# Small layers of a four-layer attention kernel: a third PSUM bank in turns, and a group's heads in another bank

**Profile.** The page is one execution under the profiler, slowest core; times in us unless marked ns, Lnnn a source line. Parts: engine busy times, 40 slices in busy tenths (PEclk is TensorE's granted clock), DMA queues, the critical chain, the costliest instruction groups (busy, mean ns, idle before and its releaser), DMA issues.

```text
span 2462.2 us, 47083 instructions
## 1 busy us (share of the span) xinstructions
PE 2249.7 (91%) x16926; PEld 1402.8 (57%) x16926; DVE 1825.3 (74%) x4358; ACT 1191.0 (48%) x2557; POOL 792.7 (32%) x796
## 2 busy tenths in 40 slices
PE   4888988899999999999999898888888899999997
PEld 2455655666655555555555454555555566666666
DVE  2677777886677777777777677878788887777774
ACT  2666666554333333333333335556566655555553
POOL 5211111104456666565756563111111111111000
PEclk6899999999999999999999999999999999999998
DMA  2452222210001011011110123232223332233210
GB/s 78 142 165 52 62 69 69 69 33 35 27 22 48 22 48 44 26 53 35 51 35 35 59 52 124 68 107 75 71 68 79 79 78 79 79 80 80 71 33 3
DMA packets 55475, 154.07 MB, mean 63 GB/s; under 512 B 12700, under 2 KB 17764, under 8 KB 52684
## 3 DMA queue, kind: packets, MB, share of 16 engines
q1 hardware_dynamic: 55244, 151.06, 21.6%
HBM read 123.76 MB, written 27.06 MB: 61 GB/s over the span
## 4 chain that ended last, share of the span: by engine, by line
PE 65%; DVE 20%; issue 7%; ACT 5%; POOL 2%; DMA 1%; DVEq 0%; SPq 0%; ACTq 0%; POOLq 0%
PE bank L972 9%; PE bank L1021 9%; DVE mxp L1708 7%; PE bank L924 7%; PE bank L1000 6%; PE bank L979 4%; PE bank L852 4%; PE bank L794 4%; PE bank L922 3%; PE bank L693 2%; PE bank L818 2%; DVE early L1704 2%; PE bank L666 2%; PE bank L977 1%; DVE x L1594 1%
## 5 line engine op out<-in xcount | busy, mean ns | idle before, releaser
L1261 ACT ACTIVATE P<-bank 128x400 f32<-128x400 f32 x1304 | 643.5, 505 | 800.9 <-PE bank L979 572.4
L1708 DVE TENSOR_REDUCE mxp<-bank 100x1 f32<-100x482 f32 x1152 | 746.1, 655 | 298.2 <-PE bank L924 152.6
L924 PE MATMUL bank<-KS,qreg 97*128 97x482 bf16 x1152 | 433.9, 377 | 73.9 <-DVE mxp L1708 58.1
L633 POOL TENSOR_TENSOR accP<-accP,P 128x400 f32<-128x400 f32 x352 | 366.9, 1042 | 330.6 <-ACT P L1249 199.0
L979 PE MATMUL bank<-qreg,KS 128*128 128x200 bf16 x2304 | 392.3, 251 | 10.6 <-ACT qreg L1278 7.4
L1704 DVE CUSTOM_DVE_ANT_0 early<-bank,early 100x482 f32<-100x482 f32 x384 | 245.8, 656 | 94.8 <-PE bank L924 88.3
L1021 PE MATMUL bank<-P,vreg 128*128 128x400 f32 x768 | 312.6, 502 | 0.8 <-ACT P L1249 0.8
L979 PEld LDWEIGHTS bank<-qreg,KS 128*128 128x128 bf16 x2304 | 218.3, 100 | 161.4 <-issue 32.0
L1249 ACT ACTIVATE P<-P 128x400 f32<-128x400 f32 x232 | 124.5, 537 | 381.1 <-DVE P L1733 368.2
L1000 PE MATMUL bank<-P,vreg 128*32 128x300 f32 (+1 forms) x4608 | 269.2, 341 | 2.9 <-ACT P L1261 0.6
L535 POOL TENSOR_TENSOR rstd_S<-rstd_S,half_power 100x1 f32<-100x1 f32 x32 | 17.6, 550 | 670.2 <-DVE rstd_S L1338 670.1
(11 more groups left out here) (237 smaller groups left out, 3453.1 us busy)
## 6 DMA issues: line engine op xcount, KB each, us to landing
KS<-scratch_k SPq DMA_DIRECT2D x288, 90.4 KB
KS<-scratch_odd SPq DMA_DIRECT2D x288, 90.4 KB
ctxT<-in_ctxT SPq DMA_DIRECT2D x31, 768.0 KB, 4.6
scratch_k<-kpreg SPq DMA_DIRECT2D x12, 1084.5 KB, 4.7
scratch_odd<-kpreg SPq DMA_DIRECT2D x12, 1084.5 KB, 4.9
switch_w<-in_swq SPq DMA_DIRECT2D x8, 1280.0 KB, 6.2
switch_w<-in_swv SPq DMA_DIRECT2D x8, 1280.0 KB, 5.7
vreg<-in_ctxN SPq DMA_DIRECT2D x8, 768.0 KB, 4.2
```

What stands on the lines that cost most here:

```text
L633: pool.tensor_tensor(dst, dst, src, ALU.add).then_inc(*did("p_added", s, g, c))
L924: mm = pe.matmul(dst, qreg[0:BIAS_ROW + 1, t % 2, own], KS[0:BIAS_ROW + 1, h // 2, cols], start=True, stop=True)
L1261: act.activation(P[0:CW, n, :], bank[c % 2][0:CW, 0:GW], ACT.Exp).then_inc(*did("exp", s, g, c))
L1708: V_.reduce_max(mxp[:, GH * g + i, ch:ch + 1], src, AX).then_inc(*did("max_chunk", t, n))
```

**Timings so far.**

| what | value |
|---|---|
| time, median of 3 runs (lowest to highest) | 2461.34 us (2460.5 to 2464.89) |
| the profiled execution: time, span | 2464.05 us, 2462.2 us |
| TensorE matmul (PE) busy | 2249.7 us, 91% |
| TensorE weight load (PEld) busy | 1402.8 us, 57% |
| VectorE (DVE) busy | 1825.3 us, 74% |
| ScalarE (ACT) busy | 1191.0 us, 48% |
| GpSimd (POOL) busy | 792.7 us, 32% |
| chain that ended last | PE 65%, DVE 20%, issue 7%, ACT 5% |

**Computes.**

```python
q, k, v = heads(norm(x) @ Wq + bq), heads(ctx @ Wk + bk), heads(ctx @ Wv + bv)
scores = einsum("bhnd,bhmd->bhnm", q, k) * scale
attn   = softmax(scores, axis=-1)
out    = einsum("bhnm,bhmd->bhnd", attn, v)
x = x + merge(out) @ Wo + bo
x = x + ffn_l(norm(x))
```

**Change tried.** In the small layers, banks 2, 3 and 5 are given out in turns to the products of the maxima and to the rows of shifts (one turn for every product, one for each row); a table made ahead, `TENANTS`, says which bank each takes and whose reading of it must be waited for. Layer 1 and the first slot of layer 2 keep two banks for the products and bank 5 for the shifts. A group's heads go to columns 400 to 436 of bank 4, behind the weighed values, instead of bank 5; ScalarE copies them to SBUF (a part of `qt_odd`), where VectorE reads them at the end of a slot. TensorE makes the heads at step 5 of a group instead of step 7, and the first weighed values of a group at step 7 instead of step 6, after ScalarE's copy of the heads.

```diff
@@ -105,6 +105,34 @@
 KEYED = [t for t in range(SLOTS) if layer(t) != 1]
+def tenants():
+    place, turn, last = {}, 0, {}
+    for t in range(SLOTS):
+        two = layer(t) == 1 or t == 2 * B
+        turn = 0 if two else turn
+        for n in range(STEPS):
+            if n % CT == 2:
+                s, g = (t, n // CT - 1) if n >= CT else (t - 1, GROUPS - 1)
+                if s >= 0 and layer(s) != 1:
+                    b = 5 if two else (2, 3, 5)[turn % 3]
+                    place["shift", s, g] = b, ("heads", s - 1, GROUPS - 2 + g) if s == 2 * B and g < 2 else last.get(b)
+                    last[b] = "shift", s, g
+                    turn += 1
+            b = 2 + n % 2 if two else (2, 3, 5)[turn % 3]
+            place["max", t, n] = b, last.get(b)
+            last[b] = "max", t, n
+            turn += 1
+    b = (2, 3, 5)[turn % 3]
+    place["shift", SLOTS - 1, GROUPS - 1] = b, last[b]
+    return place
+TENANTS = tenants()
 def last_values(s):
@@ -362,9 +390,10 @@
         as_bf16 = [bank[i][:, :].bitcast(BF16) for i in range(8)]
-        heads_ps = bank[5][0:T, 0:H * VW]
         wide_ps, sums_ps = bank[5][:, 0:2 * T], bank[5][:, 2 * T:4 * T]
-        shift_small = as_bf16[5][STACK:ROWS, 400:400 + GW]
+        heads_ps = bank[4][0:T, GW:GW + GH * VW]
+        heads_in = qt_odd[0:T, 1280:1280 + H * VW]
         def unit_ps(*key):
             return bank[st.bank_of(*key)]
@@ -893,6 +922,10 @@
                                    start=(c == 0), stop=(c == 2))
                 mm.then_inc(*filled("y1", p))
+            def read(held):
+                return seen({"max": "max_chunk", "shift": "shift", "heads": "oT"}[held[0]], *held[1:])
             def max_scores(t, n):
                 g, k = divmod(n, GH * NCH)
                 i, ch = divmod(k, NCH)
@@ -912,10 +945,11 @@
                             pe.wait_ge(*seen("q_ones", t))
                 if k == 0 and l != 1:
                     pe.wait_ge(*seen(f"ks_in{g}", t))
-                if (t, n) >= (0, 2):
-                    pe.wait_ge(*seen("max_chunk", t - (n < 2), (n - 2) % STEPS))
-
-                dst = bank[2 + n % 2][:, 0:CH]
+                at, held = TENANTS["max", t, n]
+                if held:
+                    pe.wait_ge(*read(held))
+                dst = bank[at][:, 0:CH]
                 own = slice(h * T, h * T + 128)
                 cols = slice(ch * CH, (ch + 1) * CH)
                 if l == 1:
@@ -927,14 +961,10 @@
             def shift_T(t, g):
-                if g == 1:
-
-                    if t and layer(t - 1) != 1:
-                        pe.wait_ge(*seen("heads_taken", t - 1))
-                    elif t:
-                        pe.wait_ge(*seen("oT", t - 1, GROUPS - 1))
-                elif layer(t if g else t - 1) == 1 and (t, g) != (B, 0):
-                    pe.wait_ge(*(seen("oT", t, g - 2) if g else seen("oT", t - 1, GROUPS - 2)))
+                if (t, g) == (B, 1):
+                    pe.wait_ge(*seen("shift", B - 1, GROUPS - 1))
+                elif layer(t) == 1 and (t, g) != (B, 0):
+                    pe.wait_ge(*(seen("oT", t, g - 2) if g >= 2 else seen("oT", t - 1, GROUPS - 2 + g)))
                 pe.wait_ge(*seen("maxima", t, g))
                 if layer(t) == 1:
@@ -945,8 +975,11 @@
                                        identb[0:T, 0:T], start=True, stop=True, skip_group_check=True)
                     mm.then_inc(*(filled("first_shift", t) if (t, g) == (B, 0) else did("shift_ps", t, g)))
                     return
+                at, held = TENANTS["shift", t, g]
+                if held:
+                    pe.wait_ge(*read(held))
                 for n in range(4):
-                    mm = pe.transpose(shift_small[:, n * T:(n + 1) * T], MZ[:, 2 * g + n // 2, n % 2, :], identb[0:T, 0:T])
+                    mm = pe.transpose(as_bf16[at][STACK:ROWS, n * T:(n + 1) * T], MZ[:, 2 * g + n // 2, n % 2, :], identb[0:T, 0:T])
                 mm.then_inc(*did("shift_ps", t, g))
             def scores(s, g, c):
@@ -984,6 +1017,12 @@
                 pe.wait_ge(*seen("exp", s, g, 4 * u + 3))
                 if u == 0:
+                    if g:
+                        pe.wait_ge(*seen("heads_in", s, g - 1))
+                    elif s and layer(s - 1) != 1:
+                        pe.wait_ge(*seen("heads_in", s - 1, GROUPS - 1))
+                if u == 0:
                     if g:
                         pe.wait_ge(*seen("o_copied", s, g - 1))
                     elif s:
@@ -1005,13 +1044,14 @@
             def heads_out(s, g):
                 pe.wait_ge(*seen("o_copied", s, g))
                 for i in range(GH):
-                    h = GH * g + i
-                    mm = pe.matmul(bank[5][0:T, h * VW:(h + 1) * VW], Osb[:, i * T:(i + 1) * T],
+                    mm = pe.matmul(heads_ps[:, i * VW:(i + 1) * VW], Osb[:, i * T:(i + 1) * T],
                                    picks[:, i, :], start=True, stop=True, skip_group_check=True)
                 mm.then_inc(*did("heads", s, g))
             def wide_values(s, g, c):
                 pe.wait_ge(*seen("exp", s, g, c))
+                if (s, g, c) == (B, 0, 0):
+                    pe.wait_ge(*seen("heads_in", s - 1, GROUPS - 1))
                 if c == 0:
                     if g:
                         pe.wait_ge(*seen("o_copied", s, g - 1))
@@ -1063,12 +1103,12 @@
                 ns, ng = divmod(s * GROUPS + g + 1, GROUPS)
                 if c == 10 and 0 <= ns < SLOTS:
                     shift_T(ns, ng)
-                if 0 <= s < SLOTS and layer(s) != 1 and c in (6, 10):
-                    values(s, g, c // 4 - 1)
+                if 0 <= s < SLOTS and layer(s) != 1 and c in (7, 10):
+                    values(s, g, int(c == 10))
                 if 0 <= ps_ < SLOTS and layer(ps_) != 1:
                     if c == 2:
                         values(ps_, pg, 2)
-                    if c == 7:
+                    if c == 5:
                         heads_out(ps_, pg)
                 if 0 <= s < SLOTS and layer(s) == 1 and c >= 5:
                     for n in {5: (0, 1), 6: (2, 3)}.get(c, (c - 3,)):
@@ -1177,6 +1217,8 @@
                 for half in (0, 1):
                     yield 16 + 4 * half
                     act.wait_ge(*full("qt", t, 2 * half))
+                    if t == B + 1:
+                        act.wait_ge(*seen("heads_taken", B - 1))
                     if t == B:
                         act.wait_ge(*seen("k_parts", t - 1))
                         act.wait_ge(*seen("scores", t - 2, GROUPS - 1, CT - 1))
@@ -1275,8 +1317,15 @@
                     act.activation(lifts[STACK:STACK + 1, g % 2, :], bank[5][STACK:STACK + 1, 0:GW], ACT.Copy
                                    ).then_inc(*did("shift", t, g))
                     return
-                act.activation(QS[t % 2][STACK:ROWS, 2 * g:2 * g + 2, :].rearrange("p a n -> p (a n)"), shift_small, ACT.Copy
-                               ).then_inc(*did("shift", t, g))
+                act.activation(QS[t % 2][STACK:ROWS, 2 * g:2 * g + 2, :].rearrange("p a n -> p (a n)"),
+                               as_bf16[TENANTS["shift", t, g][0]][STACK:ROWS, 0:GW], ACT.Copy).then_inc(*did("shift", t, g))
+            def heads_out(s, g):
+                act.wait_ge(*seen("heads", s, g))
+                if g == 0 and s and layer(s - 1) != 1:
+                    act.wait_ge(*seen("heads_taken", s - 1))
+                act.activation(heads_in[:, 36 * g:36 * g + 36], heads_ps, ACT.Copy).then_inc(*did("heads_in", s, g))
             def group_out(s, g):
@@ -1304,6 +1353,8 @@
                 ps_, pg = divmod(s * GROUPS + g - 1, GROUPS)
                 if 0 <= ps_ < SLOTS and c == (3 if layer(ps_) == 1 else 4):
                     group_out(ps_, pg)
+                if c == 5 and 0 <= ps_ < SLOTS and layer(ps_) != 1:
+                    heads_out(ps_, pg)
                 ns, ng = divmod(s * GROUPS + g + 1, GROUPS)
                 if c == 10 and 0 <= ns < SLOTS:
                     shift(ns, ng)
@@ -1493,8 +1544,8 @@
                     return
                 e = MOE[l][0]
                 yield 8
-                dve.wait_ge(*seen("heads", p, GROUPS - 1))
-                o3 = heads_ps.rearrange("t (h d) -> t h d", h=H)
+                dve.wait_ge(*seen("heads_in", p, GROUPS - 1))
+                o3 = heads_in.rearrange("t (h d) -> t h d", h=H)
                 m = link(V_.reciprocal(rsum[:, :], o3[:, :, DH:VW].rearrange("t h d -> t (h d)")), F)
                 dve.wait_ge(*m)
                 V_.tensor_tensor(attn[:, :].rearrange("t (h d) -> t h d", h=H), o3[:, :, 0:DH],
@@ -1695,7 +1746,7 @@
                 i, ch = divmod(k, NCH)
                 l = layer(t)
                 dve.wait_ge(*seen("max_scores", t, n))
-                src = bank[2 + n % 2][0:T, 0:CH]
+                src = bank[TENANTS["max", t, n][0]][0:T, 0:CH]
                 if l == 3:
                     if n == 0:
```

**Outcome.** The edit cost 0.7% of the run time.

The changed kernel took 2487.75 us (median of 4 runs, 2479.74 to 2488.56) against 2463.11 us before; the ratio is 1.007 with an interval of 1.0047 to 1.0093 (the medians by themselves lie 1.0% apart). It is slower by 0.7%, small but clear of the noise, where 0.9% faster was forecast.

The account below looks back on a forecast made before the run. The prediction took TensorE's idle time in bank handovers with VectorE, not the longer chain through VectorE, as the most a third bank could give. It summed 2461 - 37 + 16 = 2440 us, between 2405 and 2466.

Parts of the forecast that it names:

- TensorE was short of buffer: Layers 0, 2 and 3: TensorE and VectorE wait for each other in turn, neither full; TensorE idles 73.9 us before the products.
- a third bank would return about 37 us: Products of the maxima: half of TensorE's 73.9 us idle time comes back, as shifts borrow the third bank; about -37 us.
- the wait before the heads would cost 16 us: Heads behind step 5's scores: TensorE waits 0.56 us for ScalarE's copy, mostly hidden; mean 0.17 us in 96 groups, +16 us.
- ScalarE's new copies stay off the path: ScalarE's added copies of the heads, small beside a group's 0.50 us copy, were to lengthen nothing; no time was charged.
- the later first values have what they need: A group's first weighed values, issued later, were to find their inputs ready by then; no time was charged.
- The strongest way to the other side: The 0.56 us wait comes in every group (+54 us), the third bank returns a third (-25 us): 2490 us; slower had 0.14.

**Why the prediction was wrong.**

**The main cause.** The change put TensorE's heads right behind the scores of step 5, where ScalarE's copy of the weighed values, queued behind the exponential of step 4, isn't done. TensorE takes its work in the order of the program and stops: 36.1 us of waits in 69 places, 0.52 us each. This wait took back more than the third bank gave. With the copy moved one step earlier and nothing else altered the kernel took 2420.94 us (ratio to before 0.9806) instead of 2487.75 us (1.007); with the heads one step later instead, 2435.32 us (0.9853).

**That TensorE was short of buffer, and that a third bank would return about 37 us: right.** TensorE's idle time before the products of the maxima fell from 73.9 to 15.6 us, more than the half that was forecast, and some of it came back elsewhere. In time the third bank is worth 38.7 us once nothing waits before the heads: 2459.64 us with two banks and the early copy, 2420.94 us with three. With the wait in place it is worth 8 us: 2495.72 us with two banks, 2487.75 us with three.

**That the wait before the heads would cost 16 us: wrong, and this is the step that failed.** It cost 66.8 us: 2487.75 us with the wait and 2420.94 without (from two separate comparisons; by the ratios 2.6% of the time before, about 65 us). Two things were wrong in it.

The first is how often the wait comes. The length of one was read rightly from the trace of before (0.56 us by the times of scores and copy; 0.60 us in the trace after). But side work of TensorE was taken to hide two thirds of it, a mean of 0.17 us in 96 groups. It came in 69 of the 96, a mean of 36.1 / 96 = 0.38 us. The trace of before could have told much of this: in 54 of the 94 groups where the two can be paired, the copy ended after the scores of step 5, by 27.3 us in all.

The second is that the wait was priced at its idle time alone. The idle times of the forecast, 37 us less before the products and 16 more before the heads, came out at 58.3 less and 35.5 more. The balance is nearly the one that was forecast, by luck, as both were larger; and yet the kernel became slower. Between the profiled executions with and without the wait, 58.1 us apart, 28.2 are idle time of TensorE (204.8 against 176.6) and 29.9 are busy time (2273.1 against 2243.2). Two parts of this busy time can be told from the traces:

- Lost overlap. Without the wait the heads start while the scores ahead of them still run, 0.18 us after these began (1589.92 and 1590.10); with it they start 0.94 us after (1605.38 and 1606.32). Over the 96 groups the time from one start to the other sums to 57.5 us with the wait and 11.6 without, 45.9 us apart, of which 35.4 are idle time (36.4 against 1.0). The other 10.5 us are overlap that the wait took away.
- The clock. In layer 2 it stood at 0.93 to 0.95 with the wait and at 1.00 without; in one place TensorE sat idle for 0.60 us before the heads at 1606.32, and from 1607.7 to 1617.9 us it ran at 1.2 GHz. In the whole execution TensorE was busy at 1.2 GHz for 135.5 us with the wait and 97.1 us without. Half of the difference, 19.2 us, is an estimate of what this cost, as eight matmuls of one kind took 2.02 us at this level and 1.11 us at the other. The Trainium skill, "TensorE: Matmul & The Clock Gate", section Terms, puts the penalty of throttled time at its length times the share of the clock that is withheld, half at this level. The traces agree: 10.5 and 19.2 us make 29.7 of the 29.9 us.

With two banks the wait cost little beyond its length: 31.5 us of it cost 36.1 us (2495.72 against 2459.64), and the mean clocks of these two kernels' runs were about the same (0.969 to 0.976 with the wait, 0.972 to 0.978 without). That the clock falls more behind the wait when there is a third bank is what the traces show; why is not shown.

**That ScalarE's new copies stay off the path, and that the later first values have what they need: right.** TensorE sat idle for 0.6 us before the weighed values after the change.

**The strongest way to the other side** was put at 2490 us, by a wait of 0.56 us in every group and a third bank that returns only a third. The time came within 3 us of that, but by luck: the wait came in 69 groups and not in 96, the bank could return all that was hoped, and lost overlap and the slower clock, which the forecast had not named, made up for both.

**Layer 3 shows the trade without the clock.** There the granted clock was 1.00 in the main stretch of both kernels. Summed over the layer, TensorE's idle time before the products fell by 11.7 us (13.1 to 1.4), that before the heads grew to 8.5 us and that before the projections of the values by 2.4 us; from its first scores to the end of the program it took 507.7 us against 508.1. With the early copy the wait before the heads was 0.6 us there, and it took 499.4 us.

**What stays open.** In layer 0, between 100 and 560 us, TensorE stood at 1.2 GHz for 23.9 us with the changed kernel and with the early copy alike, and for none before the change; two banks with the early copy had 27.3 us there. So neither the wait before the heads nor the third bank alone explains it. The seven falls of the changed kernel there came shortly after other idle times of TensorE: four after 1.58 us before a feed-forward part, which waited for VectorE, three after 0.94 us before scores, which waited for ScalarE's copy of a row of shifts. Before the change the waits of 0.94 us were there too and no fall followed, and in the place of the longer ones stood two, of 0.94 and 0.88 us, before products. Why the clock falls in the one kernel and not in the other was not settled; the kernel with the early copy is faster in spite of it.

**What to carry to other kernels.**

When a deeper buffer needs another piece of work moved, price the move as carefully as the buffer: look up in many repeats, not one, when the operand of the moved work is ready, and when the engine would now reach it. On an engine that works in the order of its program a consumer placed right behind its producer's slot stops everything after it, and the stop costs the overlap at its edge and here a slower clock besides its idle time, so leave a step between them: issue the producer earlier or the consumer later. If a change with a sound reason comes out slower, read which wait is new before dropping it; here one step in the order turned 1.007 into 0.9806.

**What the runs showed of the hardware.**

In layer 2 of the changed kernel TensorE waited 29 times before the heads, 0.6 us at most, and the granted clock fell to 1.2 GHz shortly after eight of these waits; shortly after the other 21 it did not fall. Eight matmuls of one kind took nearly twice as long at that level (the second row) as at 2.4 GHz (the first):

```profile
1603.94 1.11 PE L847 MATMUL bank<-qt_odd,hm 64*100 64x128 f32 x8
...
1787.97 2.02 PE L847 MATMUL bank<-qt_odd,hm 64*100 64x128 f32 x8
```

Executions of one kernel differ by the clock too: the four of the changed kernel had mean clocks of 0.968, 0.964, 0.963 and 0.964, and took 2479.74, 2487.74, 2487.76 and 2488.56 us. ScalarE's copy of a 100x36 piece took 0.20 us, that of a 128x400 piece 0.50 us.
